# Delta layer: 32x32 chunk matrices inverted column by column (a product and a subtraction for each column, all of a chunk on one engine) in place of row sums

### What is the reference?

```
tril_strict = jnp.tril(jnp.ones((CHUNK, CHUNK), bool), -1)
A = jnp.where(tril_strict, kb @ jnp.swapaxes(k, -1, -2), 0.0)
eye = jnp.eye(CHUNK, dtype=q.dtype)
inv = solve_triangular(eye + A, jnp.broadcast_to(eye, A.shape), lower=True)
u = inv @ v
w = inv @ kb
```

### What was edited?

The inversion goes by columns instead of rows. For column `c` = 0 to 30 of the lower triangle, every later column `i` > `c` of the transposed inverse loses (column `c` of it) x `A[i, c]`. That is an outer product of `c + 1` by `31 - c` elements for each chunk, and a subtraction in place of the same size. Over the loop that is sum((c+1)*(31-c)) = 5,456 products and 5,456 subtractions for one chunk. There are no sums any more, so nothing must go to VectorE: each engine does both steps of its own chunks. VectorE has 6 of the 8 chunks and GpSimd 2 (`POOLED` 3 becomes 2), each with its own `tmp`, and neither waits for the other inside the loop.

Column `c` of `A` is needed contiguously, so `A` is stored transposed: in `delta_inputs` the two operands of the product change places, and the mask is the upper triangle. The number and shape of these products stay.

```diff
-                for to, left, right in ((ps_a, out["kbT"][par], kT[par]), (ps_at, kT[par], out["qT"][par])):
+                for to, left, right in ((ps_a, kT[par], out["kbT"][par]), (ps_at, kT[par], out["qT"][par])):
...
-    POOLED = 3
+    POOLED = 2
+    LAST = CHUNK - 1
...
-    tmp = ph.sb("tmp", [U, HALF, CHUNK - 1, CHUNK - 1])
+    own, pooled = slice(0, HALF - POOLED), slice(HALF - POOLED, HALF)
+    tmp = [ph.sb(f"tmp{n}", [U, (HALF - POOLED, POOLED)[n] * CHUNK * CHUNK // 4]) for n in range(2)]
...
-    def multiply(eng, i, chunks):
-
-        n = chunks.stop - chunks.start
-        return eng.tensor_tensor(tmp[:, chunks, 0:i, 0:i], inv[:, 0:i, chunks, 0:i].rearrange("p j n k -> p n j k"),
-                                 a[:, i, chunks, 0:i].unsqueeze(2).broadcast_to([U, n, i, i]), ALU.mult)
-
-    def sum_up(i, chunks):
-        return nc.vector.tensor_reduce(inv[:, 0:i, chunks, i].rearrange("p j n -> p n j"), tmp[:, chunks, 0:i, 0:i],
-                                       AXIS.X, ALU.add, negate=True)
+    def product_of(c, chunks, t):
+
+        rows, below, n = c + 1, LAST - c, chunks.stop - chunks.start
+        return t[:, 0:rows * n * below].rearrange("p (j n i) -> p j n i", j=rows, n=n)
+
+    def multiply(e, c, chunks, t):
+
+        rows, below, n = c + 1, LAST - c, chunks.stop - chunks.start
+        return e.tensor_tensor(product_of(c, chunks, t), inv[:, 0:rows, chunks, c].unsqueeze(3).broadcast_to([U, rows, n, below]),
+                               a[:, c, chunks, c + 1:].unsqueeze(1).broadcast_to([U, rows, n, below]), ALU.mult)
+
+    def subtract(e, c, chunks, t):
+
+        left = inv[:, 0:c + 1, chunks, c + 1:]
+        return e.tensor_tensor(left, left, product_of(c, chunks, t), ALU.subtract)
...
-            for i in range(1, CHUNK):
-
-                at_least(pool, s.pool_sums, i - 1)
-                multiply(nc.gpsimd, i, pooled).then_inc(s.pool_products, 1)
+            for c in range(LAST):
+                at_least(pool, s.pool_updates, c)
+                multiply(nc.gpsimd, c, pooled, tmp[1]).then_inc(s.pool_products, 1)
+                pool.wait_ge(s.pool_products, c + 1)
+                subtract(nc.gpsimd, c, pooled, tmp[1]).then_inc(s.pool_updates, 1)
...
-            for i in range(1, CHUNK):
-
-                at_least(dve, s.sums, i - 1)
-                multiply(nc.vector, i, own).then_inc(s.products, 1)
-
-                dve.wait_ge(s.pool_products, i)
-                sum_up(i, pooled).then_inc(s.pool_sums, 1)
-
-                dve.wait_ge(s.products, i)
-                sum_up(i, own).then_inc(s.sums, 1)
+            for c in range(LAST):
+                at_least(dve, s.updates, c)
+                multiply(nc.vector, c, own, tmp[0]).then_inc(s.products, 1)
+                dve.wait_ge(s.products, c + 1)
+                subtract(nc.vector, c, own, tmp[0]).then_inc(s.updates, 1)
...
-    chunk_masks = np.stack([np.tril(lower, -1), lower.T], 1)
+    chunk_masks = np.stack([np.triu(lower.T, 1), lower.T], 1)
```

More of the change, by code:

```diff
@@ L1237, in delta_inverse @@
     ph = Phase(nc, "delta_inverse", spare)
-    s = ph.signals("loaded zeroed ones products sums pool_products pool_sums stored")
+    s = ph.signals("loaded zeroed ones products updates pool_products pool_updates stored")
     U = seqs * GH * 2
     HALF = CHUNKS // 2
-    POOLED = 3
+    POOLED = 2
+    LAST = CHUNK - 1
     a = ph.sb("a", [U, CHUNK, HALF, CHUNK])
     inv = ph.sb("inv", [U, CHUNK, HALF, CHUNK])
-    tmp = ph.sb("tmp", [U, HALF, CHUNK - 1, CHUNK - 1])
+    own, pooled = slice(0, HALF - POOLED), slice(HALF - POOLED, HALF)
+    tmp = [ph.sb(f"tmp{n}", [U, (HALF - POOLED, POOLED)[n] * CHUNK * CHUNK // 4]) for n in range(2)]
     def dma_rows(eng, sem, sb, dram, load):
@@ L1255, in dma_rows @@
                     eng.dma_start(far, sbuf).then_inc(sem, 16)
-    own, pooled = slice(0, HALF - POOLED), slice(HALF - POOLED, HALF)
-    def multiply(eng, i, chunks):
-        n = chunks.stop - chunks.start
-        return eng.tensor_tensor(tmp[:, chunks, 0:i, 0:i], inv[:, 0:i, chunks, 0:i].rearrange("p j n k -> p n j k"),
-                                 a[:, i, chunks, 0:i].unsqueeze(2).broadcast_to([U, n, i, i]), ALU.mult)
-    def sum_up(i, chunks):
-        return nc.vector.tensor_reduce(inv[:, 0:i, chunks, i].rearrange("p j n -> p n j"), tmp[:, chunks, 0:i, 0:i],
-                                       AXIS.X, ALU.add, negate=True)
+    def product_of(c, chunks, t):
[8 more added lines that the diff above has]
+        return e.tensor_tensor(left, left, product_of(c, chunks, t), ALU.subtract)
     with nc.Block() as block:
@@ L1273, in _ @@
             dma_rows(sp, s.loaded, a, d["a"], True)
-            sp.wait_ge(s.sums, CHUNK - 1)
-            sp.wait_ge(s.pool_sums, CHUNK - 1)
+            sp.wait_ge(s.updates, LAST)
+            sp.wait_ge(s.pool_updates, LAST)
             dma_rows(sp, s.stored, inv, d["inverseT"], False)
```

### What does the profiler show before the change?

One profiled execution on the slowest core, in us unless ns is written; L12 is line 12 of the kernel. 1 busy time (PEld: TensorE's weight loads), 2 busy tenths in 40 slices (PEclk: granted clock), 3 DMA queues, 4 the chain that ended last, 5 costly groups with the idle time before them and its releaser, 6 DMA issues. The chain is left out here.

```text
span 6103.5 us, 116402 instructions
## 1 busy us (share of the span) xinstructions
PE 4483.5 (73%) x42137; PEld 2681.3 (44%) x42137; DVE 4201.7 (69%) x10257; ACT 2355.1 (39%) x4425; POOL 1749.2 (29%) x2105
## 2 busy tenths in 40 slices
PE   4799997675730565665766659999766699887998
PEld 3122222433410554443334424545344577666776
DVE  7688885887968112686989947777599455475554
ACT  3488886202410002442001126666411344323443
POOL 2455552101433000232014334444234211163110
PEclk9699999988865557665877759999877799988999
DMA  1222221000331424110000023323000000000001
GB/s 40 49 51 51 51 52 21 0 0 34 124 97 27 117 78 96 54 36 20 0 0 0 0 35 57 60 53 62 8 0 0 19 0 0 1 1 1 0 0 28
DMA packets 229331, 202.47 MB, mean 33 GB/s; under 512 B 24035, under 2 KB 202815, under 8 KB 228287
## 3 DMA queue, kind: packets, MB, share of 16 engines
q1 hardware_dynamic: 228927, 196.97, 13.8%
HBM read 118.67 MB, written 72.88 MB: 31 GB/s over the span
## 5 line engine op out<-in xcount | busy, mean ns | idle before, releaser
L534 DVE TENSOR_REDUCE rotary_maxima<-rotary_ps_s 128x1 f32<-128x512 f32 x1024 | 644.3, 684 | 112.6 <-PE rotary_ps_s L697 110.8
L534 DVE TENSOR_REDUCE alibi_maxima<-alibi_ps_s 128x1 f32<-128x128 f32 (+3 forms) x1024 | 451.8, 485 | 230.3 <-PE alibi_ps_s L705 223.6
L2077 DVE SCALAR_TENSOR_TENSOR x<-moe_ps_out,moe_weights,x 128x128 f32 (+1 forms) x1024 | 285.6, 344 | 460.4 <-PE moe_ps_out L2118 432.8
L782 ACT ACTIVATE rotary_probs<-rotary_ps_s 128x512 f32<-128x512 f32 x1024 | 553.0, 597 | 123.4 <-PE rotary_ps_s L721 120.8
L2118 PEld LDWEIGHTS moe_ps_out<-w_moe_w,moe_hidden 128*128 128x128 f32 x4096 | 495.0, 192 | 108.5 <-issue 80.8
L2118 PE MATMUL moe_ps_out<-w_moe_w,moe_hidden 128*128 128x128 f32 x4096 | 500.6, 275 | 0.0
L2105 PE MATMUL moe_ps_hidden<-moe_z,w_moe_w 128*128 128x512 f32 x1024 | 489.8, 601 | 0.0
L2167 ACT ACTIVATE moe_hidden<-moe_ps_hidden,w_moe_b 128x512 f32<-128x512 f32 x512 | 346.1, 688 | 360.9 <-PE moe_ps_hidden L2105 349.3
L782 ACT ACTIVATE alibi_probs<-alibi_ps_s 128x512 f32<-128x512 f32 (+3 forms) x1024 | 395.1, 441 | 210.4 <-PE alibi_ps_s L729 206.7
L957 PE MATMUL moe_ps_experts<-w_moe_w,moe_normedT 128*128 128x512 f32 x512 | 309.0, 756 | 126.0 <-DVE moe_others L925 126.0
L217 POOL TENSOR_TENSOR moe_rstd<-moe_meanvar,eps 128x4 f32<-128x4 f32 x64 | 12.8, 201 | 1218.9 <-DVE moe_meanvar L190 1218.9
(11 more groups left out here) (470 smaller groups left out, 10829.4 us busy)
## 6 DMA issues: line engine op xcount, KB each, us to landing
rotary_parts<-rotary_part SPq DMA_DIRECT2D x96, 128.0 KB, 2.2
rotary_q_stack<-rotary_parts SPq DMA_DIRECT2D x192, 64.0 KB
rotary_k_stack<-rotary_parts SPq DMA_DIRECT2D x192, 64.0 KB
convolve_bands<-in_filters SPq DMA_DIRECT2D x192, 64.0 KB, 2.5
alibi_parts<-alibi_part SPq DMA_DIRECT2D x96, 128.0 KB, 2.4
alibi_q_stack<-alibi_parts SPq DMA_DIRECT2D x192, 64.0 KB
alibi_k_stack<-alibi_parts SPq DMA_DIRECT2D x192, 64.0 KB
delta_n<-convolved SPq DMA_DIRECT2D x16, 256.0 KB, 2.0
```

The costliest lines, as they stand in the source:

```text
L534: v.tensor_reduce(maxima[:, blk, 2 * pair + two:2 * pair + two + 1], ps_s1[(j - 1 + u) % 3][:, 0:keys_of(blk)], AXIS.X, ALU.max).then_inc( ...
L782: nc.scalar.activation(probs[u % 8][:, 0:T - lo], ps_s2[(j - 2 + u) % 3][:, 0:T - lo], ACT.Exp).then_inc(s.exp_made, 1)
L2077: v.scalar_tensor_tensor(xb, ps_out[e % 2][:, b:b + 1, :], weights[par][:, b, e:e + 1], xb, ALU.mult, ALU.add).then_inc(s.added, 1)
```

### What were the times without the change?

| | us |
|---|---|
| three runs | 6112.35, 6103.29, 6120.96 |
| median of these | 6112.35 |
| the profiled execution | 6105.31 |
| its span from first to last instruction | 6103.5 |
| the stretch from the first product to the last sum in `delta_inverse` | 170.05 |
| VectorE busy in that stretch | 168.89 |
| GpSimd busy in that stretch | 73.02 |

### What was expected?

No engine fills the span; the inversion's 170 us, set by VectorE's chain, lie on the path. Turns of 68.4 + 20.0 + 24.0 + 2.5 = 114.9, taken as 115, save 55: 6112.35 - 55 = 6057 us, range 6040 to 6080.

### What happened to the run time?

The kernel now needs 0.89% less time.

| | before | changed |
|---|---|---|
| runs, us | 6086.22 to 6120.96 (5) | 6043.99 to 6051.12 (5) |
| median, us | 6109.14 | 6047.01 |
| span of the profiled execution, us | 6103.5 | 6044.8 |
| the loop of `delta_inverse`, us | 170.05 | 114.21 |

The changed kernel takes 6047 us, where 6057 us had been predicted with a range of 6040 to 6080. The medians differ by 62 us. The ratio of the two kernels' times is put at 0.9911 (95% interval 0.9898 to 0.9924), which is 54 us less, between 46 and 62. The profiled spans differ by 58.7 us, and 55.8 of them are the loop's; 1.5 lie ahead of it and 1.4 behind.

The account below looks back on a forecast made before the run.

Parts of the forecast that it names:

- VectorE's 1.045 ns an element: Inversion loop, VectorE's products and subtractions: 65,472 elements at 1.045 ns, adding 68.4 us.
- GpSimd's product 1.83: Inversion loop, GpSimd's products: 10,912 elements at 1.83 ns, from the output phase, adding 20.0 us.
- its subtraction 2.2: Inversion loop, GpSimd's subtractions in place: 10,912 elements at 2.2 ns, adding 24.0 us.
- 2.5 us: Inversion loop: allowance for handing over in 124 turns and for the short first and last columns.
- The fixed starts: VectorE in the loop: 62 x 0.18 = 11.2 us, hidden under GpSimd's turns, added only if that cover is gone.
- The lower bound of 108 us: Loop length with all of GpSimd's work at 1.83 ns an element, giving a program time of 6050 us.
- Forecast A: Inversion loop: both engines read two SBUF tensors and take turns, loop 115 us, program 6057 us; chance 0.80.
- The signs named beforehand: Profile after: loop 115 us, column 15 durations some 2.6 us, alternating starts and ends, both engines ending within 1 us.
- Rival B: Inversion loop: no hold, engines work side by side, VectorE alone sets 80 us, program 6022 us; chance 0.06.
- Rival C: Inversion loop: GpSimd dearer by column layout, 3.7 ns for products, loop 135 us, program 6078 us; chance 0.09.
- Rival D: Inversion loop: each of 124 turns costs x, loop 112.4 + 124x, no gain at 0.46 us; chance 0.05.
- No cost elsewhere: Around the loop: load, store and other stages keep their lengths within 1 us; the operand swap changes no wait.

### Why was the prediction right?

**The sum.** Predicted for the loop 115 us, measured 114.2. Its terms: VectorE's 1.045 ns an element was 1.05 in the turns of column 15; GpSimd's product 1.83 was 1.87; its subtraction 2.2 was 2.23. With column 15's prices the terms give 65,472 x 1.05 + 10,912 x 1.87 + 10,912 x 2.23 = 113.5. Over all columns, from end to end, VectorE's turns come to 69.6 us (68.4 predicted), GpSimd's products to 21.6 (20.0) and its subtractions to 23.0 (24.0); these hold the hand-overs and the short first and last columns, for which 2.5 us had been put on top: together they are 1.8 us more than the 112.4 of the three terms. So the terms were each right to within 1.6 us, and that the sum came within 1 us is in part luck. The fixed starts lay under the other engine's turn, as said: alone on VectorE the loop is 103.3 us, and 87,296 x 1.045 = 91.2 leaves 12.1 of starts and gaps, near the 62 x 0.18 that the prediction put at 11.2 for the cover being gone.

Two slips in the working changed nothing. The lower bound of 108 us leaves out the 2.5 us; with them it is 110.8 us and 6053. And (6.37 - 1.792) / 2,115 is 2.16 ns, not 2.17.

**Forecast A** rested on two places of the trace of before, one in this loop and one in another phase. The changed loop has the pattern of the second from its first column to its last. The signs named beforehand came too: durations of 2.62 and 2.54 us in column 15, and the two engines ending 0.08 us apart.

**Rival B**, side by side, was priced at 80 us. It did not happen in the changed kernel, and it did as soon as the operands were moved: 82.8 us, longer by the added waits. So the price was right and the condition was wrong, which is the most useful outcome for a rival: it showed where the next gain lay.

**Rival C**, GpSimd dearer for reading a column, fell: 1.10 us for 512 elements alone, less than the subtraction's 1.27. The Trainium skill's surcharge for an inner step over 8 bytes (GPSIMD Engine Reference, "Performance pitfalls for Q7 kernels") would not apply by its letter, as the prediction had said. These durations agree: they show no such surcharge.

**Rival D**, a price for each hand-over, fell: by its own formula, 112.4 + 124x = 114.2, x is 0.015 us, where 0.46 would have taken the whole gain.

**No cost elsewhere.** The stretches of load and store in the earlier trace rows and above have a round time as their outer bound, not an event, so their lengths can't be compared. These rows can, the first two from before and the last two from the changed kernel: VectorE's last mask instruction ahead of the loop, and TensorE's first product behind it.

```profile
1754.42 0.69 DVE L1119 TENSOR_TENSOR convolved<-delta_in_ps_attn,w_d_masks 128x512 f32<-128x512 f32 x1 [2.29 <-PE delta_in_ps_attn L1176]
1991.16 0.65 PE L1370 MATMUL delta_state_ps_r<-convolved 32*32 32x32 f32 x32 [236.78 <-DMA convolved<-delta_attnT]
...
1752.88 0.69 DVE L1119 TENSOR_TENSOR convolved<-delta_in_ps_attn,w_d_masks 128x512 f32<-128x512 f32 x1 [1.92 <-PE delta_in_ps_attn L1176]
1934.73 0.65 PE L1372 MATMUL delta_state_ps_r<-convolved 32*32 32x32 f32 x32 [181.90 <-DMA convolved<-delta_attnT]
```

From the mask's end to the loop are 34.24 us before and 34.30 after; from the loop to the product 31.76 and 32.65. Both are within the 1 us that had been allowed. The operand swap in `delta_inputs` can't be seen beside the scatter of the loop's start. The clock stands at 0.50 in all three stretches, as before.

**The total** came 10 us below the point forecast. 6109.14 - 6047.01 = 62.1 us is 6.3 more than the loop's 55.8. I have no cause for these; the baseline's own runs spread over 35 us, the start of the loop over 16 us in kernels that are equal up to it, and the interval of 46 to 62 us has the loop's 55.8 well inside, so they are left as scatter.

**The cause.** The trace of before could not show what an operand in PSUM does. It does not count as a second one from SBUF: VectorE's subtraction took 1.76 us beside GpSimd and 2.54 us in turns. The Trainium skill's rule of the shared read interface (SBUF — State Buffer, "Who interferes with whom") says that a VectorE instruction with at most one SBUF input does not contend with GpSimd, outside modes that a `tensor_tensor` doesn't have. Every run here agrees with it. All of GpSimd's instructions in these loops read two tensors from SBUF; whether one that reads a single tensor takes turns too was not tested.

### What carries over to other kernels?

Before work is split between VectorE and GpSimd, look at what their instructions read: where both read two tensors from SBUF, the times of the two add up, and in this loop the third and the fourth chunk given to GpSimd made it some 10 us longer each. Recorded busy shares of 98% and 96% on the two engines say nothing there; subtract one engine's end from the other's to get the work. Moving one operand of VectorE's instruction to PSUM takes it out of the turns, at no cost an element here, and only then is a balanced split worth looking for.

### What did the runs show of the hardware beyond what was expected?

- An instruction that stands still for its turn has most of its start behind it: GpSimd's 512-element product takes 1.10 us alone and 0.96 in its turn, the subtraction 1.27 and 1.14. Turns are a little cheaper than the sum of the durations alone.
- A second semaphore wait before an instruction whose signal has long been given still went with about 0.07 us more idle time on VectorE (0.10 us before each product against 0.03): 2 us in a loop of 31 columns, half of the net gain from moving the last operand to PSUM (86.7 to 82.8 us). That it is the wait itself was not tested alone.
- The program ahead of the loop, equal in all kernels of the column form, ended anywhere within 16 us. Changes of this size are read from the stage's own length.
